# Four-layer convolution network: a tap's four samples handed on as one group in the deformable loops

## The edit

ScalarE signals `mul` once per tap, by four, instead of once per pair, by two. VectorE waits for that signal once per tap, runs the second corner of all four samples, then the third, then the fourth, and signals `cmb` once, by four. The helper `after` is called after every tap, as before. Instructions, tiles and transfers stay the same in number and size.

```diff
--- before.py
+++ after.py
@@ -1271,8 +1271,8 @@
                             act.wait_ge(sem(name[0] + "_tr"), past(name, "tr") + t * TAPS + (k + 1))
                         mul = nc.scalar.activation(samp[:, (u * TAPS + k) % 2, s, :], ring[place][:, 0, :], ACT.Copy,
                                                    scale=coefw[:, u, 0, s * TAPS + k:s * TAPS + k + 1])
-                        if s % 2:
-                            mul.then_inc(sem(name[0] + "_mul"), 2)
+                        if s == SUB - 1:
+                            mul.then_inc(sem(name[0] + "_mul"), SUB)
                     if k:
                         turned(name, t, u, k - 1)
                     elif prev:
@@ -1738,26 +1738,23 @@
                 nc.vector.tensor_copy(coefw[:, u, :, :], coef[:, :, ds(t * UNITS, UNITS)])\
                     .then_inc(sem(name[0] + "_cst"), 1)
                 dve.wait_ge(sem(name[0] + "_cst"), past(name, "cst") + t + 1)
-                for n0 in range(0, UNITS, 2):
-                    k = n0 // SUB
+                for k in range(TAPS):
+                    n0 = k * SUB
+                    dve.wait_ge(sem(name[0] + "_mul"), past(name, "mul") + t * UNITS + n0 + SUB)
                     for j in (1, 2, 3):
-                        for n in (n0, n0 + 1):
-                            s = n % SUB
-
-                            if j == 1 and n == n0:
-                                dve.wait_ge(sem(name[0] + "_mul"), past(name, "mul") + t * UNITS + (n + 2))
-                            elif j > 1:
-                                dve.wait_ge(sem(name[0] + "_ch2"), past(name, "ch2") + t * (2 * UNITS) + (n0 * 2 + 2 * (j - 2) + (n - n0) + 1))
+                        for s in range(SUB):
+                            n = n0 + s
+                            if j > 1:
+                                dve.wait_ge(sem(name[0] + "_ch2"), past(name, "ch2") + t * (2 * UNITS) + (n0 * 2 + SUB * (j - 2) + s + 1))
                             dst = samp[:, (u * TAPS + k) % 2, s, :]
                             step = nc.vector.scalar_tensor_tensor(
                                 dst, ring[PLACES[name][t * UNITS + n]][:, j, :],
                                 coefw[:, u, j, s * TAPS + k:s * TAPS + k + 1], dst, ALU.mult, ALU.add)
                             if j < 3:
                                 step.then_inc(sem(name[0] + "_ch2"), 1)
-                            elif n > n0:
-                                step.then_inc(sem(name[0] + "_cmb"), 2)
-                    if n0 % SUB:
-                        after(k)
+                            elif s == SUB - 1:
+                                step.then_inc(sem(name[0] + "_cmb"), SUB)
+                    after(k)
 
             def residual(name, t, u, blocks, banks, ms=range(KI)):
```

## The program it belongs to

```python
# layers 0 and 2, for each tap k (layer 2 also multiplies by a mask)
sampled = (gather(y0, x0)         * ((1 - wy1) * (1 - wx1))
         + gather(y0, x0 + 1)     * ((1 - wy1) * wx1)
         + gather(y0 + 1, x0)     * (wy1 * (1 - wx1))
         + gather(y0 + 1, x0 + 1) * (wy1 * wx1))
out = einsum('bckhw,ock->bohw', sampled, w2)     # 256 -> 256 channels, 9 taps
# layer 1: 1x1, 3x3, 1x1 convolutions; layer 3: 1x1, local attention, 1x1
```

## Baseline

| | |
|---|---|
| median of 3 runs | 2028.66 us (2016.78 to 2113.88) |
| the profiled execution, its time | 2025.36 us |
| its span on the slowest core | 2023.5 us |
| busy share PE / DVE / ACT / POOL | 81% / 62% / 42% / 37% |
| HBM read / written by that core | 374.40 MB / 55.99 MB |
| time of software DMA packets, of 16 engines' span | 45.9% |

### Profiler output for the unedited kernel

The page is one execution under the profiler, slowest core; times in us unless marked ns, Lnnn a source line. Parts: engine busy times, 40 slices in busy tenths (PEclk is TensorE's granted clock), DMA queues, the critical chain, the costliest instruction groups (busy, mean ns, idle before and its releaser), DMA issues. The chain is left out here.

```text
span 2023.5 us, 19239 instructions; the slowest of 8 cores (1987.8 to 2023.5 us)
## 1 busy us (share of the span) xinstructions
PE 1635.0 (81%) x6009; PEld 1043.0 (52%) x6009; DVE 1253.4 (62%) x2697; ACT 852.0 (42%) x1528; POOL 747.9 (37%) x688
## 2 busy tenths in 40 slices
PE   7968787988888978888899973967777676789986
PEld 5845444554444544566677752633343343378643
DVE  5537665675665755577455524777777777663384
ACT  3534344353454443221566652434444444333234
POOL 0015444555645742510000004566556665400043
PEclk8888899999999999899899985989888899989988
DMA  8777799899898885200444378579999999800002
GB/s 234 248 236 246 233 309 314 268 316 298 270 300 300 287 287 176 83 1 6 161 167 166 125 235 264 171 252 309 311 306 313 300 320 312 279 25 21 0 0 83
DMA packets 157042, 431.66 MB, mean 213 GB/s; under 512 B 18818, under 2 KB 35843, under 8 KB 155789
## 3 DMA queue, kind: packets, MB, share of 16 engines
q0 software_dynamic: 84096, 306.75, 45.9%
q1 hardware_dynamic: 51551, 84.48, 13.7%
q10 hardware_dynamic: 21294, 39.22, 5.2%
HBM read 374.40 MB, written 55.99 MB: 213 GB/s over the span
## 5 line engine op out<-in xcount | busy, mean ns | idle before, releaser
L1752 DVE SCALAR_TENSOR_TENSOR arena<-arena,coefw 128x256 f32<-128x256 f32 x1302 | 532.6, 479 | 260.2 <-ACT arena L1272 177.2
L611 POOL DMA_INDIRECT arena<-tab,idxw x434 | 507.9, 1170 | 426.9 <-DVE arena L1752 266.9
L794 PE MATMUL ps<-arena,w2s 128*128 128x512 f32 x1152 | 559.7, 632 | 8.4 <-ACT arena L1257 3.3
L1272 ACT ACTIVATE arena<-arena,coefw 128x256 f32<-128x256 f32 x434 | 213.1, 507 | 427.4 <-DMA arena<-tab,idxw 334.2
L775 PE MATMUL ps<-ident,arena 128*128 128x128 f32 x1152 | 180.0, 307 | 245.7 <-DVE arena L1752 184.7
L794 PEld LDWEIGHTS ps<-arena,w2s 128*128 128x128 f32 x1152 | 226.1, 207 | 243.5 <-issue 237.4
L775 PEld LDWEIGHTS ps<-ident,arena 128*128 128x128 f32 x1152 | 148.2, 158 | 328.1 <-DVE arena L1752 237.8
L1257 ACT ACTIVATE arena<-ps 128x512 f32<-128x512 f32 x288 | 154.1, 586 | 91.5 <-PE ps L775 46.7
L684 POOL TENSOR_TENSOR gnt<-gnt,half 128x2 f32<-128x2 f32 (+1 forms) x3 | 3.1, 1031 | 380.2 <-DVE gnt L2128 380.2
L703 PE MATMUL ps<-spare_rounded,w3s_rounded 128*128 128x512 f32 x256 | 118.1, 461 | 30.9 <-issue 21.8
L815 PE MATMUL ps<-xbuf,w1s 128*128 128x512 f32 x256 | 117.2, 603 | 3.9 <-DVE xbuf L1768 3.9
(11 more groups left out here) (326 smaller groups left out, 2603.6 us busy)
## 6 DMA issues: line engine op xcount, KB each, us to landing
x<-xbuf ACTq DMA_DIRECT2D x16, 2048.0 KB, 7.4
xbuf<-in_x SPq DMA_DIRECT2D x15, 2048.0 KB
xbuf<-x SPq DMA_DIRECT2D x8, 2048.0 KB
tab<-hq SPq DMA_DIRECT2D x32, 256.0 KB, 6.3
tab<-arena SPq DMA_DIRECT2D x32, 256.0 KB, 4.5
arena<-tab,idxw POOLq DMA_INDIRECT x434
w2s<-in_w SPq DMA_DIRECT2D x2, 2304.0 KB, 10.0
w3s<-in_w SPq DMA_DIRECT2D x4, 1024.0 KB, 8.5
```

The costliest lines, as they stand in the source:

```text
L611: nc.gpsimd.indirect_dma_start(out=ring[place].rearrange("p a b -> p (a b)"), out_offset=None, in_=tab_rows, in_offset=bass.IndirectOffset ...
L794: mm = pe.matmul(ps[:, 4 + m, :], w2s[:, k, c, m * P:(m + 1) * P], sampT[:, (u * TAPS + k) % 2, c, :], start=(k == 0 and c == 0), stop=(k ...
L1272: mul = nc.scalar.activation(samp[:, (u * TAPS + k) % 2, s, :], ring[place][:, 0, :], ACT.Copy, scale=coefw[:, u, 0, s * TAPS + k:s * TAPS ...
L1752: step = nc.vector.scalar_tensor_tensor(dst, ring[PLACES[name][t * UNITS + n]][:, j, :], coefw[:, u, j, s * TAPS + k:s * TAPS + k + 1], ds ...
```

## A guess before measuring

The prediction took the supply of gathered samples to bound both sampling loops. Losses of 43 us in the second loop and 14 us in the first made 2029 + 57, about 2086 us, range 2025 to 2150.

## Measured

New time over old: 1.088, so slower.

The changed kernel takes 2201.1 us (median of 4 runs, 2193.0 to 2206.2). Its ratio to the kernel before is 1.088, with a 95% interval of 1.079 to 1.096; against about 2022 us for the kernel before that is some 178 us more.

The account below looks back on a forecast made before the run.

Parts of the forecast that it names:

- What bounds the loops: Both sampling loops: supply of gathered samples is the limit; second loop's DMA engines 95% busy at 311 GB/s.
- What the change does: Both loops: no arithmetic, bytes or gathers removed; VectorE begins at the fourth sample, GpSimd refills after twelve steps.
- the turn of a place: Ring of eight places, second loop: one cycle takes 13.4 to 15.8 us for two taps, 6.7 to 7.9 a tap.
- Combining: VectorE in the ring's cycle: a set of four places goes through twelve steps, 4.92 us.
- the step to the next gather: Ring's cycle, VectorE to GpSimd: from a finished group to the next gather, 0.78 us.
- issue: GpSimd in the ring's cycle: issuing one gather, 0.94 us.
- flight: Ring's cycle: time before the first sample of a set arrives, estimated at 1 to 2 us.
- four arrivals: Ring's cycle: samples come 1.3 us apart at best, 1.65 on average, so four take 5.2 to 6.6 us.
- multiply: ScalarE in the ring's cycle: the last sample's multiply, 0.51 us.
- The choice within the range: Second loop: 7.2 us a tap taken against 6.6, so 72 taps lose some 43 us.
- The slack of the first loop: First loop: taps at 8.7 us already slower than the ring's cycle, so only 0.2 us a tap lost, 14 us.
- The strongest counter-case: Both loops: shared HBM bandwidth limits, other cores fill gaps, VectorE's waits merge; time stays 2025 us; within 2%: 0.34.

Follow-up runs that it names:

- run 2051: Not a run number: 2051 us is a time. Changed kernel with twelve ring places in both loops instead of eight: 2048.2 and 2051.3 us.
- the late start alone: Kernel before, with ScalarE signalling multiplied samples once per tap, while VectorE still combines and releases in pairs: ratio 1.064, 2149 to 2157 us.
- the late release alone: Kernel before, VectorE starting with the first two multiplied samples and working by pairs, but signalling combined samples once per tap: 2083.6 and 2090.6 us.

## Looking back

### Why the prediction was wrong

The prediction called the kernel slower, and it is; but it gave 2086 us, in a range of 2025 to 2150, and the kernel takes 2201 us. The mechanism was right and its size was off, in both loops.

**What bounds the loops, right.** The prediction took the supply of gathered samples as the limit of both deformable loops. In the kernel before, the DMA engines of the second loop are busy 95% of the time at 311 GB/s, and twelve places instead of eight changed nothing on the core that was compared (627 steps in 340 us with eight places, 624 with twelve). In the first loop the share is 0.90 at 293 GB/s on the slowest core (240 to 690 us).

**What the change does, right.** It moves no byte and no arithmetic, but holds every sample longer in one of eight places. The prediction said that the turn of a place, from one gather into it to the next, would set the pace. It does: the turn in the second loop grew from 13.5 to 16.5 us and the DMA share fell to 0.77. With twelve places in the second loop alone, this loop went from 8.3 to 6.9 us a tap on the slowest core and its DMA share to 0.94, while the first loop stayed slow. With twelve places in both loops the changed kernel lost nearly all of its excess (seven of the eight cores needed 1979 to 2004 us, where the median core of a die needs 2002 to 2018 us before; the eighth, slower in its second loop for a reason not found, made that run 2051 us, and 2024 to 2051 us is what the kernel before takes on that chip). That is the main cause of the measured outcome: the grouped hand-overs leave the ring of eight places too short, and the DMA engines run dry once per turn.

**The size of the turn, too small.** The prediction added the parts of a turn up to 13.4 to 15.8 us and took 7.2 us a tap. The turn measures 16.5 us, 8.3 us a tap. Combining (4.84 us for 4.92) and the step to the next gather (0.78 us) were right. The rest, from the first issue to the last multiply (issue, flight, four arrivals, multiply), was put at 7.7 to 10 us and takes 3.7 + 7.0 = 10.7 us: 3.7 us from the first to the fourth issue, and 7.0 us from the fourth issue to the end of its multiply. The flight, put at 1 to 2 us, was the poorest term. The first gather of a set had been given 3.2 to 4.6 us for issue, flight and its own arrival; the median from the start of its issue to its multiply is 5.3 us. The gather issued at 1714.98 us, when nothing was in flight, is multiplied at 1720.28, and in the first two of these microseconds hardly any traffic flowed (4 and 16 GB/s).

The Trainium skill, in "DMA: Bandwidth & Descriptors", section "Anatomy of one DMA — SWDGE (gpsimd) path", gives a DMA from GpSimd a fixed cost of about 2 us and moves its bytes at 436 GB/s on top of it. For a gather of 0.52 MB that is an estimate of 3.2 us. The trace shows more, 5.3 us from the start of the issue, with three more gathers issued behind it and all eight cores gathering.

**The choice within the range, wrong.** Even so, the prediction's own upper end, 7.9 us a tap, would have given 94 us for the second loop. It took 7.2, a little below the middle, and gave no reason. In the trace the parts of a set's turn follow one another and add up to all but 0.2 us of it (4.84 + 0.78 + 10.7 = 16.3 of 16.5 us).

**The slack of the first loop, not there.** The prediction said that its taps, at 8.7 us, were already slower than the turn and would lose only 0.2 us each. On the slowest core they lost 1.4 us (8.68 to 10.05), as the median of the eight cores 1.0 us (8.6 to 9.6). The 13.4 to 15.8 us had been put together from rows of the second loop. In the first loop, where other transfers share the DMA engines, the turn was 17.2 us before the change, and it grew to 19.9 us. A sample was held 4.2 us longer (10.2 for 6.0 us), and its gather got only 1.9 us faster (9.3 for 11.2 us): that was all the slack there was. Twelve places for the first loop brought it back to 8.3 to 8.55 us a tap.

**The two halves.** With the late start alone the kernel took 1.064 times the time of before (some 130 us more), with the late release alone about 3% (64 us) more. The prediction did not part them. After that, the estimate for the experiments had each half cost 30 to 70 us, as each takes 2.4 us of combining off the turn; for the late start this was half of what it costs. A slow issue explains a part of it: with the places of the first pair released while VectorE still combined the second, 34 of 201 gathers of the second loop took 2.55 us on average to issue instead of 0.94.

**The strongest counter-case, wrong.** It had the gaps of one core filled by the others, and the time unchanged. All eight cores lost (spans of 2159 to 2203 us, 1988 to 2024 us before), as all of them run into the same gap. VectorE's waits for ScalarE's multiply did not merge into less either: 454 us for 177 in the largest group of combining steps.

### What to carry to other kernels

Grouping hand-overs in a ring buffer costs ring places: if a group is half of the ring, the producer can only be one group ahead, and transfer, start-up and processing are laid end to end. Work out the turn of one place (issue, flight of a transfer into an empty queue, arrivals, wait for the group, processing, release) and divide it by the groups that the ring holds; where the result is near the measured pace, a longer hold goes into the time, less what the gathers gain by being fewer in flight (here 1.4 of 5.1 us), in every loop that uses the ring. A stage that looks slower than its ring needs may well be slow because of the ring's own longer turn, so measure the turn there before counting on slack.

### What the runs showed of the hardware

GpSimd's issue of an indirect gather takes 0.94 us as a rule, but in the second loop of the kernel whose VectorE starts a tap only after its fourth sample and releases the places in pairs, 34 of 201 issues took more than 1.5 us, most of them 2.4 us. All 34 began while VectorE ran three-operand steps on f32 data in SBUF, and 33 of them ended 0.8 to 1.0 us after the last step of VectorE's run, as if they had begun there (one ran from 1666.09 to 1668.64 us, with steps until 1667.69). None of the 98 issues that began with VectorE outside such steps was slow. Yet 69 of the 103 that began beside them took the usual time or a little more (under 1.5 us), and in the kernel before it was 3 of 207 in all, though 144 of those began beside such steps. What tells them apart is open.

The Trainium skill, in "SBUF — State Buffer", section "SBUF: two separate sides", says that a VectorE instruction with two SBUF inputs and a GpSimd operation that reads SBUF exclude each other for a whole instruction. The 34 slow issues agree with that, but they waited for a whole run of steps; the other 69 do not, so the trace bears it out in part only.

With all eight cores gathering 0.52 MB at a time in pairs, each got 304 to 322 GB/s at a DMA share of 0.92 to 0.97 (1320 to 1660 us of the kernel before), and half as many places again did not raise it on the core compared (318 for 322 GB/s).
